# Weights turned on the host and their taps summed by VectorE and GpSimd, with the small work placed anew

### What is the reference?

```python
def _gn(v, G=32, eps=1e-5):          # v (4, 128, 192, 192), groups along the last axis
    g = v.reshape(B_, H_, W_, G, C_ // G)
    m = jnp.mean(g, axis=(1, 2, 4), keepdims=True)
    s = jnp.var(g, axis=(1, 2, 4), keepdims=True)
    return ((g - m) / jnp.sqrt(s + eps)).reshape(v.shape)

def conv(x, kernel_w, kernel_b):     # kernel_w (128 * 7, 128); offsets and centre do not reach the output
    kern = jnp.einsum('bchw,fc->bfhw', x, kernel_w) + kernel_b[None, :, None, None]
    kern = kern.reshape(B, O, K, H, W)
    return jnp.einsum('bchw,bokhw->bohw', x, kern)

x = x + conv(_gn(x), L0_conv_kernel_w, L0_conv_kernel_b)
x = x + conv(_gn(x), L1_conv_kernel_w, L1_conv_kernel_b)
```

### What does the change do?

The host turns W 0 into (c, o, k) and W 1 into (c, k, o), both of the same size as before. VectorE sums the taps of W 0 in one reduction; GpSimd sums those of W 1 in four additions placed after the fourth broadcast of job 0. The identity, the 2 x 7 turning matmuls and ScalarE's two copies are gone. VectorE squares group 0 alone, and ScalarE group 1 as the others. VectorE's additions have places of their own, thirteen of them later than straight behind their multiply, and GpSimd's work is placed by broadcast, four to a job, instead of by unit. The same ten jobs are added by DMA. All places of small work and the order of the stores have new values. The form that adds a residual by a GpSimd instruction is in the code, but no job uses it.

```diff
-ADD_BY_DMA = (0, 1, 2, 3, 4, 5, 7, 8, 9, 11)
-SQUARE0_ON_DVE = (0, 1)
-
-ROWS_PLACES = (-0.95, 0.1, 0.2, 2.05, 2.15, 2.45, 4.05, 4.15, 4.3, 5.1, 7.05, 7.2, 8.05, 10.1, 10.4, 13.05, 13.15,
-    13.3, 13.4, 14.1, 14.2, 20.05, 20.15, 20.3, 23.05, 23.15, 23.2, 26.05, 26.15, 26.35, 28.05, 28.15)
-SQUARE_PLACES = (None, None, 0.15, 2.1, 0.3, 2.3, 4.1, 2.2, 2.35, 4.35, 4.2, 7.1, 7.25, 10.05, 10.25, 10.3, 10.15,
-    13.1, 13.2, 13.35, 14.05, 14.15, 15.1, 20.1, 20.2, 20.25, 20.35, 23.1, 23.35, 26.1, 26.25, 28.1)
...
-W_ACT_PLACES = {("weights", 0): 0.05, ("weights", 1): 0.35}
-
-S_PLACES = (-0.9, -0.75, 0.05, 2.05, 3.05, 5.05, 7.05, 8.05, 9.1, 11.05, 12.05, 13.1, 15.05, 17.05, 20.05, 22.05,
-    23.05, 24.1, 25.05, 27.05, 28.05, 29.1, 34.05, 36.05, 40.05, 41.05, 42.05, 47.05, 48.05, 50.05, 52.05, 53.05)
-STAT_PLACES = (-0.85, 1.05, 4.05, 9.05, 13.05, 18.05, 24.05, 29.05, 37.05, 43.05, 49.05, 54.05)
-W_PE_PLACES = {("warm up", 0): -0.95, ("turn", 0): -0.8, ("rows", 0): -0.7, ("turn", 1): 1.1}
-
-STEP_PLACES = ((-0.9, -0.85, -0.8, -0.75, -0.55, -0.45, -0.4, -0.35, -0.3),
-               (2.05, 3.05, 3.1, 3.15, 3.2, 3.25, 3.3, 3.35, 3.4),
...
-OTHER_DVE_PLACES = {("square", 0): -0.95, ("biases", 0): -0.7, ("square", 1): -0.65, ("rows", 0): -0.6, ("biases",
-    1): -0.5}
-
-ADD_PLACES = {0: 8.05, 1: 21.05, 2: 14.05, 3: 27.05, 4: 29.05, 5: 34.05, 7: 40.05, 8: 44.05, 9: 53.05, 11: 57.05}
-
-STORE_ORDER = (0, 2, 1, 3, 4, 5, 6, 7, 8, 9, 10, 12, 13, 11, 14)
+ADDED_BY = ("vvvvvvvvvvvvvvvv", "ddddddvdddvdvvvv")
+SQUARE0_ON_DVE = (0,)
+
+ROWS_PLACES = (-0.98, 0.06, 0.1, 1.04, 2.06, 2.12, 2.18, 3.04, 4.06, 4.12, 6.02, 7.08, 9.02, 9.06, 10.04, 10.1,
+    11.04, 12.02, 13.04, 13.08, 14.1, 16.04, 18.04, 18.06, 20.02, 22.08, 23.02, 23.06, 25.02, 26.04, 27.04, 27.08)
+SQUARE_PLACES = (None, 0.04, 0.08, 2.02, 2.08, 2.1, 2.16, 2.04, 4.02, 5.02, 4.08, 7.06, 7.04, 9.04, 11.06, 10.08,
+    8.04, 13.02, 14.06, 14.04, 14.08, 18.02, 9.08, 10.06, 22.02, 19.04, 22.04, 22.06, 25.04, 27.02, 25.08, 27.06)
+MEAN_SQUARE_PLACES = (-0.96, 0.12, 2.14, 4.04, 7.02, 10.02, 13.06, 15.02, 19.02, 23.04, 25.06, 27.1)
...
+S_PLACES = (-0.98, 1.02, 1.04, 3.02, 3.06, 5.02, 6.02, 7.02, 8.04, 9.02, 10.02, 14.02, 16.02, 17.02, 18.02, 20.02,
+    21.02, 22.02, 23.04, 24.02, 28.02, 31.02, 33.02, 34.02, 37.02, 39.02, 43.02, 45.02, 46.02, 49.04, 52.02, 53.02)
+STAT_PLACES = (-0.96, 2.02, 5.04, 8.02, 12.02, 18.04, 23.02, 29.02, 35.02, 44.02, 49.02, 54.02)
+W_PE_PLACES = {('warm up', 0): -0.99, ('rows', 0): -0.94}
+
+STEP_PLACES = ((-0.94, -0.92, -0.9, -0.86, -0.84, -0.82, -0.78, -0.74, -0.72),
+               (1.54, 1.56, 1.58, 1.6, 1.62, 1.64, 1.66, 1.68, 1.7),
+               (5.54, 5.56, 5.58, 5.6, 5.62, 5.64, 5.66, 5.68, 5.7),
...
+OTHER_DVE_PLACES = {('square', 0): -0.98, ('taps', 0): -0.96, ('rows', 0): -0.88, ('biases', 1): -0.8, ('biases',
+    0): -0.76}
+LATE_ADDS = {(1, 1): 4.02, (2, 0): 5.02, (8, 1): 18.02, (9, 1): 20.02, (10, 0): 21.04, (11, 0): 23.02, (16, 0):
+    33.02, (26, 0): 53.04, (28, 0): 57.04, (29, 0): 59.02, (29, 1): 60.02, (30, 1): 62.02, (31, 0): 63.02}
+OTHER_POOL_PLACES = {('taps', 1): 3.02}
+RESIDUAL_PLACES = {3: 35.02, 5: 36.02, 6: 51.02, 13: 59.02, 12: 60.02, 15: 67.02, 18: 88.02, 20: 95.02, 24: 103.02,
+    27: 115.02}
+
+STORE_ORDER = (0, 1, 2, 4, 3, 5, 6, 7, 8, 9, 10, 12, 11, 13, 14)
 
...
-        act = dict(W_ACT_PLACES)
+        act = {}
         for p, job in enumerate(self.jobs):
             act["rows", p] = ROWS_PLACES[p]
             if not self.squared_by_dve(job):
...
         dve = dict(OTHER_DVE_PLACES)
         dve.update({("step", n, i): at for n, places in enumerate(STEP_PLACES) for i, at in enumerate(places)})
+        dve.update({("add", p, a): LATE_ADDS.get((p, a), UNITS * p + a + 0.5) for p, job in enumerate(self.jobs)
+                    for a in range(UNITS) if ADDED_BY[job[0]][job[1]] == "v"})
+        pool = dict(OTHER_POOL_PLACES)
+        pool.update({("residual", p): at for p, at in RESIDUAL_PLACES.items()})
         self.act = self.by_place(act, len(self.jobs))
         self.pe = self.by_place(pe, UNITS * len(self.jobs))
-        self.dve = self.by_place(dve, 2 * UNITS * len(self.jobs))
-        self.pool = self.by_place({("add", g): at for g, at in ADD_PLACES.items()}, UNITS * len(self.jobs))
-        self.turn_at = self.sums_after_turn()
+        self.dve = self.by_place(dve, UNITS * len(self.jobs))
+        self.pool = self.by_place(pool, C // QUADRANT * len(self.jobs))
+        self.y_users = [p for p, job in enumerate(self.jobs) if ADDED_BY[job[0]][job[1]] != "v"]
 
...
-        def by_dma(p):
+        def added_by(p):
             layer, g = jobs[p]
-            return layer == 1 and g in ADD_BY_DMA
+            return ADDED_BY[layer][g]
...
                 if g == X_AHEAD_OF_W:
-                    sp.dma_start(w_in[:, 0], w0.rearrange("(o k) c -> o (k c)", k=TAPS)).then_inc(w_loaded[0], 16)
+                    sp.dma_start(w_in[:, 0], w0).then_inc(w_loaded[0], 16)
                 sp.dma_start(x_sb[:, g], x[g]).then_inc(x_loaded[g], 16)
                 if g == W1_AFTER:
-                    sp.dma_start(w_in[:, 1], w1.rearrange("(o k) c -> o (k c)", k=TAPS)).then_inc(w_loaded[1], 16)
+                    sp.dma_start(w_in[:, 1], w1).then_inc(w_loaded[1], 16)
 
...
-            def weights(l):
-
-                act.wait_ge(w_turned, l + 1)
-                nc.scalar.activation(wt[:, l], turned[l], ACT.Copy).then_inc(wt_ready, 1)
-
...
-            def spread(p, a):
-
-                if a == 0:
+            def spread(p, j):
+
+                if j == 0:
                     pool.wait_ge(rows_scaled, p + 1)
                     wait(pool, y_ready, UNITS * (p + 1 - S_RING))
-                for j in range(ROWS // UNITS * a, ROWS // UNITS * (a + 1)):
-                    row = slice(QUADRANT * j, QUADRANT * (j + 1))
-                    nc.gpsimd.partition_broadcast(s_wide[:, p % S_RING, ROW * j:ROW * (j + 1)],
-                                                  s_rows[row, p % ROW_RING], channels=C).then_inc(s_spread, 1)
-
-            def add_by_dma(g):
-
-                pool.wait_ge(y_ready, UNITS * (slot[1, g] + 1))
-                pool.dma_start(x_sb[:, g], y_sb[:, ADD_BY_DMA.index(g) % Y_RING],
-                               accum_op=ALU.add).then_inc(y_added[g], 16)
+                row = slice(QUADRANT * j, QUADRANT * (j + 1))
+                nc.gpsimd.partition_broadcast(s_wide[:, p % S_RING, ROW * j:ROW * (j + 1)],
+                                              s_rows[row, p % ROW_RING], channels=C).then_inc(s_spread, 1)
+
+            def add_residual(p, spreads):
+
+                pool.wait_ge(y_ready, UNITS * (p + 1))
+                xs, y = x_sb[:, jobs[p][1]], y_sb[:, plan.y_users.index(p) % Y_RING]
+                if added_by(p) == "d":
+                    pool.dma_start(xs, y, accum_op=ALU.add).then_inc(residual_added[p], 16)
+                else:
+                    wait(pool, s_spread, spreads)
+                    nc.gpsimd.tensor_tensor(xs, xs, y, ALU.add).then_inc(residual_added[p], 1)
+                    pool.wait_ge(residual_added[p], 1)
+
+            def sum_taps(l, spreads):
+
+                pool.wait_ge(w_loaded[l], 16)
+                wait(pool, s_spread, spreads)
+                taps = w_in[:, l].rearrange("c (k o) -> c k o", k=TAPS)
+                nc.gpsimd.tensor_tensor(tap_sums[:], taps[:, 0:3], taps[:, 3:6], ALU.add).then_inc(taps_added, 1)
+                pool.wait_ge(taps_added, 1)
+                nc.gpsimd.tensor_tensor(tap_sums[:, 0], tap_sums[:, 0], tap_sums[:, 1], ALU.add).then_inc(taps_added, 1)
+                pool.wait_ge(taps_added, 2)
+                nc.gpsimd.tensor_tensor(tap_sums[:, 2], tap_sums[:, 2], taps[:, 6], ALU.add).then_inc(taps_added, 1)
+                pool.wait_ge(taps_added, 3)
+                nc.gpsimd.tensor_tensor(wt[:, l], tap_sums[:, 0], tap_sums[:, 2], ALU.add).then_inc(wt_ready[l], 1)
+                pool.wait_ge(wt_ready[l], 1)
 
             for l, b in enumerate((b0, b1)):
                 pool.dma_start(b_in[:, l], b.rearrange("(o k) -> o k", k=TAPS)).then_inc(b_loaded[l], 16)
-            for h in range(-1, UNITS * len(jobs)):
+            for h in range(-1, ROWS * len(jobs)):
                 if h >= 0:
-                    spread(h // UNITS, h % UNITS)
+                    spread(h // ROWS, h % ROWS)
                 for item in plan.pool[h]:
-                    add_by_dma(item[1])
+                    if item[0] == "residual":
+                        add_residual(item[1], h + 1)
+                    elif item[0] == "taps":
+                        sum_taps(item[1], h + 1)
 
         @block.tensor
         def _(pe):
-            def turn_weights(l):
-                pe.wait_ge(w_loaded[l], 16)
-                if l == 0:
-                    pe.wait_ge(ident_ready, IDENT_STEPS)
-                elif turn_at > 0:
-                    wait_rows_kept(pe, turn_at - 1)
-                for k in range(TAPS):
```

(109 more changed lines are left out.)

### Where does the old version spend its time?

How to read it: one execution, slowest core, us unless ns; L and a number is a source line. 1 busy time by engine, 2 the same in 40 slices (tenths; PEclk the granted TensorE clock), 3 DMA queues, 4 the chain that set the end, 5 groups by cost and what they waited for, 6 DMA issues and landing times.

```text
span 114.8 us, 2145 instructions; the slowest of 8 cores (113.1 to 114.8 us)
## 1 busy us (share of the span) xinstructions
PE 102.4 (89%) x582; PEld 61.1 (53%) x582; DVE 100.1 (87%) x247; ACT 74.4 (65%) x195; POOL 67.6 (59%) x144
## 2 busy tenths in 40 slices
PE   4974899999899999999999999999999999988800
PEld 3744485653555556455546753853754555744400
DVE  6051894996999999999999999999999999999991
ACT  4024449999899889798799897576298666430000
POOL 5005104805949999279196699597929859199000
PEclk9999999999999999999999999999999999999975
DMA  2989999999999499653059969596965065978794
GB/s 58 256 246 296 319 300 335 361 326 325 353 301 274 102 207 378 140 124 161 0 111 198 273 252 205 212 289 116 285 132 204 2 128 117 364 149 273 305 358 164
DMA packets 6555, 25.83 MB, mean 225 GB/s; under 512 B 784, under 2 KB 784, under 8 KB 6544
## 3 DMA queue, kind: packets, MB, share of 16 engines
q1 hardware_dynamic: 5040, 19.79, 49.1%
q0 software_dynamic: 1504, 5.91, 26.9%
HBM read 10.36 MB, written 9.44 MB: 172 GB/s over the span
## 4 chain that ended last, share of the span: by engine, by line
DVE 27%; issue 19%; POOL 18%; PE 15%; DMA 12%; ACT 4%; SPq 2%; POOLq 0%; DVEq 0%
POOL s_wide L384 16%; DVE z_ps L579 15%; DMA x_sb<-x 12%; PE z_ps L458 10%; DVE x_sb L587 5%; PE rows_ps L442 4%; DVE y_sb L579 4%; POOL x_sb L390 2%; ACT act_junk L334 2%; SPq L296 1%; ACT s_rows L354 1%; DVE beta L560 1%; SPq L298 1%; DVE var L529 1%; DVE stat_ps L552 0%
## 5 line engine op out<-in xcount | busy, mean ns | idle before, releaser
L384 POOL PARTITION_BROADCAST s_wide<-s_rows x128 | 59.4, 586 | 29.3 <-ACT s_rows L354 26.2
L458 PE MATMUL z_ps<-x_sb,wt 128*128 128x288 f32 x256 | 74.4, 425 | 2.5 <-DVE x_sb L587 1.7
L458 PEld LDWEIGHTS z_ps<-x_sb,wt 128*128 128x128 f32 x256 | 44.9, 190 | 29.3 <-DVE x_sb L587 11.9
L579 DVE SCALAR_TENSOR_TENSOR z_ps<-z_ps,beta,s_wide 128x576 f32<-128x576 f32 x44 | 36.0, 819 | 0.6
L334 ACT ACTIVATE act_junk<-x_sb 128x1152 bf16<-128x1152 f32 x30 | 34.6, 1154 | 2.1 <-DMA x_sb<-x 1.3
L587 DVE TENSOR_TENSOR x_sb<-z_ps,x_sb 128x576 f32<-128x576 f32 x44 | 33.3, 756 | 0.6
L442 PE MATMUL rows_ps<-x_sb,summing 128*32 128x288 f32 x256 | 22.2, 418 | 1.9 <-DMA x_sb<-x 1.8
L326 ACT ACTIVATE s_rows<-rows_ps 128x288 f32<-128x288 f32 x32 | 12.9, 402 | 12.0 <-PE rows_ps L442 11.3
L354 ACT ACTIVATE s_rows<-s_rows,s_bias,inv_var 128x288 f32<-128x288 f32 x32 | 18.3, 618 | 2.9 <-DVE s_bias L535 2.7
L579 DVE SCALAR_TENSOR_TENSOR y_sb<-z_ps,beta,s_wide 128x576 f32<-128x576 f32 x20 | 16.1, 814 | 1.0 <-DVE beta L560 0.7
L390 POOL DMA_DIRECT2D x_sb<-y_sb x10 | 8.9, 891 | 8.1 <-DVE y_sb L579 8.1
(11 more groups left out here) (37 smaller groups left out, 34.3 us busy)
## 6 DMA issues: line engine op xcount, KB each, us to landing
x_sb<-x SPq DMA_DIRECT2D x16, 576.0 KB, 17.7
out<-x_sb SPq DMA_DIRECT2D x15, 576.0 KB, 3.3
x_sb<-y_sb POOLq DMA_DIRECT2D x10, 576.0 KB, 5.2
w_in<-w SPq DMA_DIRECT2D x2, 448.0 KB, 9.5
out<-x_sb SPq DMA_DIRECT2D x2, 288.0 KB, 2.2
b_in<-b POOLq DMA_DIRECT2D x2, 3.5 KB, 8.4
```

What stands on the lines that cost most here:

```text
L384: nc.gpsimd.partition_broadcast(s_wide[:, p % S_RING, ROW * j:ROW * (j + 1)], s_rows[row, p % ROW_RING], channels=C).then_inc(s_spread, 1)
L458: mm = nc.tensor.matmul(z_of(p, a)[:, k], wt[:, layer], unit_of(x_sb[:, g], a)[:, k], start=True, stop=True)
L579: nc.vector.scalar_tensor_tensor(out=to, in0=z, scalar=beta[:, column:column + 1], in1=unit_of(s_wide[:, p % S_RING], a), op0=ALU.add, op1 ...
```

### How fast was the old version?

| | before |
|---|---|
| time, median of 3 | 116.79 us (116.73 to 117.49) |
| span of the profiled execution, slowest core | 114.8 us |
| spans of the cores | 113.1 to 114.8 us |
| TensorE busy | 102.4 us (89%) |
| VectorE busy | 100.1 us (87%) |
| ScalarE busy | 74.4 us (65%) |
| GpSimd busy | 67.6 us (59%) |
| bytes moved | 25.83 MB |
| chain that ended last, by engine | DVE 27%, issue 19%, POOL 18%, PE 15%, DMA 12% |

### What was predicted before the run?

VectorE and TensorE were taken as full behind the first jobs. Job 1's earlier start (1.0 to 1.3 us), turning matmuls (0.5) and later adds (0.5) were summed to 2.2 us off 116.79: 114.6 us, 8 in 10 between 112.7 and 116.4.

### Faster or slower?

Slower: a run takes 17.5% more time than it did.

The changed kernel takes 137.12 us (136.84 to 138.27, 4 runs) against 116.96 us of the kernel before: 1.175 times as long (95% interval 1.169 to 1.182). It is 20 us slower; 114.6 us was forecast.

What follows compares the result with a forecast made beforehand.

Steps and rivals of the forecast that it cites:

- What bounds the kernel: Behind the first jobs, VectorE (19.63 of 20 us) and TensorE (19.91) are full; only an earlier start or few tenths can help.
- The earlier start: At the start, VectorE's own tap reduction, without waiting for group 1, brings the first multiply from 14.23 to near 11 us.
- the bias of s of chain 1: Job 1's small step on VectorE, waiting till 17.71 us behind job 0's work, was estimated to come near 16.7 us.
- The gain at job 1: Job 1, whose first multiply came at 20.02 us, comes forward by 1.0 to 1.3 us and sets the end.
- Turning matmuls and later additions: TensorE loses 1.81 us of turning matmuls, counted as 0.5 us; later adds letting multiplies go first count another 0.5 us.
- GpSimd's additions: W 1's four adds on GpSimd, priced at about 1.6 us by the 586 ns of a 288-column broadcast.
- The strongest way to the other side: GpSimd's adds start when W 1 lands, last far longer, delaying job 1's broadcasts: 118.3 us; slower by over 1%, chance 0.09.

### Why was the prediction wrong?

**What bounds the kernel.** It was said that VectorE and TensorE are full behind the first jobs, so that the time can fall only by an earlier start or small savings. That held. When the sum of W 1's taps was given to VectorE instead of GpSimd and all else of the change stayed, the kernel took 114.29 us against 116.97, and the forecast for the whole change had been 114.6.

**The earlier start.** Forecast: first multiply near 11 us, the bias of s of chain 1 near 16.7, job 1 earlier by 1.0 to 1.3 us. These were read from the kernel before's slowest core, which was also its last to begin. On the slowest core of the changed kernel the first multiply was at 10.98 us, but it was the first core to begin: at the median of the cores the first multiply came 1.1 us earlier (13.0 to 11.8), not 3.2, and the bias 0.8 us earlier (16.5 to 15.7), 1.0 forecast. So hitting 11 us was in part luck. Job 1 itself, with the additions off GpSimd, started at 17.7 instead of 18.9 us (medians over the cores), 1.2 us earlier. The gain at job 1, which is what the sum used, was right, and was worth nothing in the kernel as changed, where job 1 started at 37.9 us.

**Turning matmuls and later additions, 0.5 us each.** From job 1's start to the end the kernel before takes 94.8 us, and the change with W 1's taps summed by VectorE 93.6: 1.2 us for both together, 1.0 forecast. They were not told apart.

**GpSimd's additions: the step that failed.** They were priced at about 1.6 us from the duration of a broadcast and put at nothing in the sum, with no reason given. Running, they took 2.3 us (0.98 + 3 x 0.45), 0.7 us more. What was missed is what stands around them: a change from broadcasts to additions and one back, each with a MODIFY_POOL_CONFIG in GpSimd's queue ahead of the first instruction of the other kind. On the slowest core GpSimd stood still 12.04 us before the additions and 10.85 us after them. Every later job needs a broadcast, so VectorE stood 21.87 us, and job 1 came 19.0 us later than before (37.9 against 18.9). That is the main cause of the 20 us, shown from both sides: summing these taps on VectorE instead brings 137.12 down to 114.29 us, and putting one addition of one column (0.18 us) at the same place of the kernel before takes it from 116.97 to 134.36 us.

The Trainium skill, GPSIMD Engine Reference, section 2.1 Instruction dispatch, says that ModifyPoolConfig can bring new code into the cores' instruction memory, and that the first call to a freshly loaded kernel pays some 6 us with no visible instruction. By that page's figure I estimate 12 us for two switches. The traces agree that the instruction is there and that the time behind it has no visible instruction. With one addition put near 56 us of the kernel before the size agrees too (7.0 and 5.9 us); while the inputs load it was 9.6 to 11.6 us at the median, and there the measurement decides. The broadcasts paid again although they had run before the additions. That code is loaded in these gaps is the page's account, which no trace here shows directly.

A row of the kernel before could have warned: the same configuration instruction at 2.6 us, more than 7 us ahead of the first broadcast. There it costs nothing, as the first broadcast waits for ScalarE until 9.97 us.

**The strongest way to the other side.** The prediction's own case for a slower kernel named late broadcasts of job 1 because of GpSimd's additions, at 118.3 us. The place was right. The mechanism (additions that start when W 1 lands and run long) was wrong: they started 10.6 us after it had landed and ran 2.3 us, and so its size was 19 us short and its chance, 0.09, far too low.

**What came on top.** TensorE had nothing to do for some 20 us, and its granted clock went from 1.00 to 0.50, its 1.2 GHz level. The work that followed ran at that level for up to 10 us. With TensorE fed matmuls of constants through the gap, the stretch from job 1 to the end shrank from 95.8 to about 93.6 us on cores 0 to 3, the ones compared. The time went from 137.12 to 136.30 us, a difference that is not clear of the spread. So up to about 2 us of the loss are the clock's.

### What carries over to other kernels?

Before an engine gets a new kind of instruction, ask whether the switch to it and back costs something, and look for configuration instructions in its queue: on GpSimd one 0.18 us addition among broadcasts cost 17.4 us. Here VectorE did the same sum in 1.07 us, in a stretch in which it waited anyway. Price a new instruction by what it does to its neighbours in the queue, not by its duration, and look at who waits for those neighbours.

### What did the runs show of the hardware that was not expected?

- A change between a broadcast and an addition on GpSimd, with a configuration instruction ahead, cost 11.3 and 9.6 us (medians of the two directions) where one was put at the start of the kernel before, with the DMA engines 93% busy and more, and 7.0 and 5.9 us where it was put near 56 us, with them 1% and 66% busy. In the changed kernel the way back took 10.0 us with them 75 to 90% busy. Traffic was not varied alone, and the gaps don't grow in step with it: that it is the reason is possible and not shown.
- After a pause of TensorE near 64 us, in the kernel before with one GpSimd addition of one column near 56 us, the granted clock went to 0.50. From about 82 us to near the end it stood at 0.81, on all eight cores, with TensorE busy 10.00 of 10 us from 100 to 110 us on the core of the profile. The level of the kernel before in such a stretch is 1.00. The delay against the kernel before grew in this stretch from 10.2 to 15.5 us, so some 5 of the 15.7 us lost go with this clock and not with GpSimd's gaps. Why it stood at 0.81 was not looked into.
- A pause cost cores differently: in the changed kernel, where TensorE stood still from about 20 to 38 us, the three cores whose full clock was back before 46 us needed 93.8 to 94.0 us from job 1 to the end, and the five that had it back later 95.7 to 96.5 us.
